# Moving GpSimd's split of q and k, a head's v and three small roots in a two-layer attention kernel, and dropping one copy

## Chip, cores and metric

The kernel runs on one core of a Trainium2 chip. The metric is the device time of one execution in microseconds. The kernel before took 1783.67 us, the median of three runs (1782.86 to 1784.68).

## What is computed

Two post-norm layers act on x of 8 sequences by 512 positions by 128. Cut to what matters here, the first one is:

```
q, k, v = heads(x @ Wq.T + bq), heads(x @ Wk.T + bk), heads(x @ Wv.T + bv)      # 16 heads of 8
q, k, v = project(q), project(k), project(v)     # y * tanh(c|y|) / (c|y| + eps), by head
q = q * sigmoid(radial)
dist  = arccosh(1 + 2 * (|q|^2 + |k|^2 - 2 q.k) / ((1 - |q|^2) * (1 - |k|^2))) / c
out   = softmax(-dist / sqrt(8)) @ v
x1    = layernorm(x + out @ Wo.T + bo + x @ Wb.T + bb)
x1    = layernorm(x1 + (silu(x1 @ Wg.T) * (x1 @ Wu.T)) @ Wd.T)
```

The arccosh is computed as a logarithm of u plus roots of u, and exp of it gives the weights. The second layer (attention over the 8 sequences at each position, then a gated FFN of width 512) runs after the first and is not touched by the change.

## The kernel before

The 4096 rows are 32 tiles of 128. The attention of the first layer is cut into 32 groups, each of 4 heads of one sequence (512 by 512 scores a head). One function `segments` (L259) writes the same sequence of steps for every engine. Step i (`body(eng, i, has)`) works on several things at once: group i is at its roots and logarithms, group i+1 at its scores, group i-1 at exp and the product with v, tiles i+5 to i+8 are being prepared, tiles i-5 to i-7 being finished. `has(o)` says whether step i has a tile or group i+o. Steps 8 to 23 are one hardware loop, the others are loops of their own or written out. Engines run their own queues in order and meet at semaphores only.

**ScalarE** (`body`, L827), step i: `head_root` of the four heads of group i (heads 0 and 1 take two roots each, L752 and L754; heads 2 and 3 take one, L757, and wait for VectorE's v). After head 1's roots come three tiny roots: `norm_root(i+7)` (L761, waits for the sums of squares of tile i+7) and two `variance_root` (L783), for which `layernorm_ffn(i-7)` and `layernorm_attention(i-6)` wait. Copies of the spread reciprocals (L766) lie between. Then exp of group i-1 (L778, four heads), tanh, half of a silu, and `head_log` of group i (L772, four heads; the first waits for the first half of the product with v of group i-1, since it overwrites w).

**VectorE** (`body`, L1480), step i: `project_to_ball(i+6)` (writes y_hat, L1267, and v_hat), `layernorm_ffn(i-7)` (L1396, L1398), `layernorm_attention(i-6)` (L1376, writes y1), then for j = 0 to 3 `head_r(i+1, j)` (four instructions at L1307, each 512 columns) and `head_u(i+1, j)` (two at L1324). Between them lie `copy_y1_turned` (L1382), `ball_norms(i+6)`, `norm_newton(i+7)` and others. The end of the step is `stats_b`, `head_v(i+1, 2)` (L1333, one instruction over 2048 columns with u as both inputs), `add_bias(i+8)`, `copy_attention_turned(i-5)` (L1359), `stats_a(i-5)` (L1363 first), `sum_squares(i+8)` (L1229, waits for GpSimd's y_sq), `head_v(i+1, 3)`.

**GpSimd** (`body`, L1098), step i: `add(i, j)` issues a DMA that adds u to v in SBUF (L1039, 1 MB, once the head's roots are done); between the four of them `square_y(i+7)` (L991), `residual(i+8)` (L986), `square_yhat(i+6)` (L995). After the fourth: `keep_y1(i-6)` (L1050, copies y1 into the residual array), `hidden(i-6)` (L1057, waits for VectorE's half of the silu), `split_rows(i+6)` (L1010 to L1019: ten short instructions that split y_hat in three bf16 parts and spread them), `split_scalars(i+6)` (L1027 to L1034: seven) and `gather_v(i)` (L1046).

**TensorE** (`body`, L520), step i: spread reciprocals and scores of head 0 of group i+1, then `turn_y1(i-6)`, `ffn_up`, `ffn_gate` (these wait for y1 and for L1382), scores of head 1, then `weigh(i-1)` (L433, 32 matmuls, the product with v), then scores of heads 2 and 3 and the rest.

**SyncE** issues the transposing loads of a group's rows (L342) and the loads of x.

Of the kernel before, what the change touches and what calls it, by code (L numbers as in the profile page):

```python
# [31 lines left out]
ALU = mybir.AluOpType  # L32
# [30 lines left out]
def emit(nc, x, w_qkvb, b_qkv, w_o, b_o, b_b, curvature, radial, w_gate, w_up, w_down,  # L63
         w_qkv1, b_qkv1, b_q1, w_o1, b_o1, pos_emb, w1, w2, h1, h2, w3, ffn_scales, s3, out):
    with ExitStack() as ctx:
# [88 lines left out]
        def part(tensor, start, shape):  # L154
# [74 lines left out]
            x_loaded xt_ps xt_ev qkvb_ps qkvb_ev xres_ready ysq_ready m_ready n0_ready newton sn_ready th_ready  # L229
            ball_chain yhat_ready yhsq_ready scal_ready vp_ready rb_ready split_chain qk_ready  # L230
            turned_0 turned_1 recip_q_ps recip_q_ev score_ps r_done u_done v_done roots_done added_0 added_1 added_2 added_3 ln_done e_done pv_done first_root vg_ready ot_ev o_ps o_ev
            rz_done on_ready ont_ps ont_ev wo_ps ya_done bna_done mva_ready rsta rsta_ready y1_ready y1_copied y1t_ps y1t_ev
            up_ps up_ev gate_ps silu_done gate_tanh passed h_ready down_ps yb_done bnb_done mvb_ready rstb rstb_ready x1_ready stored setup_small
            l_on l_ont_ps l_ont_ev l_wo_ps l_sum l_stat l_var l_root l_inv l_y1 l_kept l_y1t_ps l_y1t_ev
            l_up_ps l_gate_ps l_tanh l_sums_inverted l_gated l_hidden l_down_ps
# [34 lines left out]
        def segments(eng, prologue, body, last_front, last_rest):  # L270

            def run(i, at):
                body(eng, i, lambda offset: 0 <= at + offset < (TILES if offset > -5 else LAST))

            prologue(eng)
            for first, last in ((0, 0), (1, 1), (2, 4), (5, 5), (6, 6), (7, 7), (8, TILES - 9), (TILES - 8, TILES - 8),
                                (TILES - 7, TILES - 7), (TILES - 6, TILES - 3), (TILES - 2, TILES - 2), (TILES - 1, TILES - 1), (TILES, TILES),
                                (TILES + 1, TILES + 1), (TILES + 2, TILES + 2)):  # L280
                if first == TILES + 1:
                    last_front(eng)
                if first == last:
                    run(first, first)
                else:
                    with eng.Fori(first, last + 1) as i:
                        run(i, first)
            last_rest(eng)
# [452 lines left out]
        def _(act):  # L741
# [85 lines left out]
            def body(act, i, has):  # L827
                for j in range(GH):
                    if has(0):
                        head_root(i, j)  # L830
                    if j == 1 and has(7):
                        norm_root(i + 7)
                    if j == 1 and has(-6):
                        variance_root(i - 6, *NORM_A)
                    if j == 1 and has(-7):
                        variance_root(i - 7, *NORM_B)
                    if has(1) and j < 3:
                        keep_recip_q(i + 1, j)
                if has(-1):
                    with act.If(general > 0):  # L840
                        need(act, "guarded", 4 * i, alone=True)
                    for j in range(GH):
                        head_exp(i - 1, j)
                if has(7):
                    tanh(i + 7)
                if has(-6):
                    silu(i - 6)
                for j in range(GH):
                    if has(0):
                        head_log(i, j)  # L850
# [126 lines left out]
        def _(pool):  # L977
# [67 lines left out]
                need(pool, "pv_done", 2 * n, alone=True)  # L1045
                nc.gpsimd.tensor_copy(VG[:], VP[:, ds((n // QT) % 3 * QT, QT), ds(g * GH, GH), :]).then_inc(S["vg_ready"], 1)  # L1046

            def keep_y1(k):
                need(pool, "y1_ready", k + 1, alone=True)
                nc.gpsimd.tensor_copy(XR[:, k, :], Y1[:]).then_inc(S["y1_copied"], 1)  # L1050

            def hidden(k):

                need(pool, "silu_done", k + 1, alone=True)
# [43 lines left out]
            def body(pool, i, has):  # L1098
                if has(0):
                    add(i, 0)  # L1100
                if has(-1) and has(7):
                    square_y(i + 7)
                if has(0):
                    add(i, 1)
                if has(8):
                    residual(i + 8)
                if has(0):
                    add(i, 2)
                if has(6):
                    square_yhat(i + 6)  # L1110
                if has(0):
                    add(i, 3)
                if has(-6):
                    keep_y1(i - 6)
                if has(-6):
                    hidden(i - 6)
                if has(6):
                    split_rows(i + 6, i + 1)
                if has(6):
                    split_scalars(i + 6)  # L1120
                if has(0):
                    gather_v(i)

# [67 lines left out]
        def _(dve):  # L1191
# [58 lines left out]
            def project_to_ball(k, before):  # L1250

                base = [k * 7]

                def link(ins):
                    base[0] += 1
                    ins.then_inc(S["ball_chain"], 1)
                    dve.wait_ge(S["ball_chain"], base[0])

                dve.wait_ge(S["sn_ready"], k + 1)
                link(nc.vector.reciprocal(RD[:], NRM[:, 5, :]))  # L1260
                dve.wait_ge(S["th_ready"], k + 1)
                link(nc.vector.tensor_tensor(RT[:], TH[:], RD[:], ALU.mult))

                link(nc.vector.tensor_tensor(RT[:, 0:NH], RT[:, 0:NH], RAD2, ALU.mult))
                need(dve, "split_chain", k * 7)
                y3 = Y[:, k % 2, :].rearrange("p (h d) -> p h d", d=HD)
                nc.vector.tensor_tensor(YH[:].rearrange("p (h d) -> p h d", d=HD), y3[:, 0:2 * NH],  # L1267
                                        RT[:, 0:2 * NH].unsqueeze(2).to_broadcast([P, 2 * NH, HD]),
                                        ALU.mult).then_inc(S["yhat_ready"], 1)
                if before is not None:  # L1270
                    need(dve, "vg_ready", before)
                nc.vector.tensor_tensor(VP[:, k % (3 * QT), :, 0:HD], y3[:, 2 * NH:3 * NH],
                                        RT[:, 2 * NH:3 * NH].unsqueeze(2).to_broadcast([P, NH, HD]),
                                        ALU.mult).then_inc(S["vp_ready"], 1)

            def ball_norms(k):

                base = [k * 7 + 3]

                def link(ins):  # L1280
                    base[0] += 1
                    ins.then_inc(S["ball_chain"], 1)
                    dve.wait_ge(S["ball_chain"], base[0])

                dve.wait_ge(S["yhsq_ready"], k + 1)
                link(nc.vector.tensor_reduce(N2[:, 0, :], YH2[:].rearrange("p (h d) -> p h d", d=HD), AX.X, ALU.add))
                nc.vector.tensor_scalar(SS[:, 0, :], N2[:, 0, 0:NH], 0.25, None, ALU.mult)
                link(nc.vector.tensor_copy(SS[:, 1, :], N2[:, 0, NH:2 * NH]))
                link(nc.vector.tensor_scalar(N2[:, 1, :], SS[:, 0:2, :].rearrange("p s h -> p (s h)"), -1.0, 1.0, ALU.mult, ALU.add))
                link(nc.vector.tensor_scalar(N2[:, 2, :], N2[:, 1, :], TINY, FLOOR, ALU.add, ALU.max))  # L1290
                nc.vector.reciprocal(SS[:, 2, :], N2[:, 2, 0:NH]).then_inc(S["scal_ready"], 1)
                nc.vector.reciprocal(RB[:, k % (3 * QT), :], N2[:, 2, NH:2 * NH]).then_inc(S["rb_ready"], 1)
# [67 lines left out]

            def stats(k, src, dst, st, ps_sem, y_sem, bn, mv):
                need(dve, ps_sem, k + 1)
                nc.vector.tensor_tensor(dst[:], PB, XR[:, k, :], ALU.add).then_inc(S[y_sem], 1)  # L1363
                need(dve, y_sem, k + 1)
                nc.vector.bn_stats(st[:, 0:6], dst[:]).then_inc(S[bn], 1)
                need(dve, bn, k * 2 + 1, alone=True)
                nc.vector.bn_aggr(st[:, 6:8], st[:, 0:6]).then_inc(S[bn], 1)
                need(dve, bn, k * 2 + 2)
                nc.vector.tensor_scalar(st[:, 8:9], st[:, 7:8], LN_EPS, None, ALU.add).then_inc(S[mv], 1)

            def layernorm_attention(k):
                dve.wait_ge(S["rsta"], k + 1)
                nc.vector.reciprocal(STA[:, 10:11], STA[:, 9:10]).then_inc(S["rsta_ready"], 1)
                dve.wait_ge(S["rsta_ready"], k + 1)
                need(dve, "y1_copied", k)
                nc.vector.tensor_scalar(Y1[:], YA[:], STA[:, 6:7], STA[:, 10:11], ALU.subtract,  # L1376
                                        ALU.mult).then_inc(S["y1_ready"], 1)

# [20 lines left out]
                                        ALU.mult).then_inc(S["x1_ready"], 1)  # L1399

            def stats_b(k):
                dve.wait_ge(S["y1_copied"], k + 1)
                stats(k, None, YB, STB, "down_ps", "yb_done", "bnb_done", "mvb_ready")

            def stats_a(k):
                dve.wait_ge(S["qkvb_ev"], k + 1)
                stats(k, None, YA, STA, "wo_ps", "ya_done", "bna_done", "mva_ready")

            def prologue(dve):
                chain = [0]  # L1410
# [69 lines left out]
            def body(dve, i, has):  # L1480
# [46 lines left out]
                    add_bias(i + 8)  # L1527
                if has(-5):
                    copy_attention_turned(i - 5)
                if has(-5):  # L1530
                    stats_a(i - 5)
                if has(8):
                    sum_squares(i + 8)
                if has(1):
                    head_v(i + 1, 3)

            X4 = XR[:, LAST:TILES, :]

# [281 lines left out]
```

## Time and profile before

| | us |
|---|---|
| median of three runs | 1783.67 |
| the profiled execution | 1781.04 |
| its span | 1779.2 |
| VectorE busy | 1408.4 (79%) |
| ScalarE busy | 1218.5 (68%) |
| TensorE matmul busy | 1135.2 (64%) |
| GpSimd busy | 615.9 (35%) |

The profiled execution lies 2.63 us below the median, and its span 1.84 us below its own time. In the 40 slices of the profile the first layer takes the first 27 or so; there VectorE and ScalarE are both at eight or nine tenths, TensorE at five or six with a granted clock between 0.5 and 0.8 of full speed, and the second layer takes the rest.

### The profile page before, as it was taken

The page shows a single profiled execution, that of the slowest core. Times are in us where ns is not written, and L with a number is a line of the kernel's source. Part 1 is how long each engine was busy: PE and PEld are TensorE (multiplying, and loading weights), DVE is VectorE, ACT ScalarE, POOL GpSimd, SP SyncE. Part 2 cuts the span into 40 slices and gives each one's busy share as a digit, 9 for nine tenths or more (in the row PEclk, how much of TensorE's full clock was granted, in tenths as well). Part 3 has the DMA queues.
Part 4 walks back from the last instruction along what each step waited for, and adds up shares of the span by engine and source line. Part 5 has one row for each costly group of instructions (what it writes and reads, how often), then busy time and mean ns, then how long its engine had stood idle before and what let it go on. Part 6 is the DMA issues. An engine that isn't in the chain of part 4 may idle for free. (4 is left out here: it accounts for less than half of the span.)

```text
span 1779.2 us, 19280 instructions
## 1 busy us (share of the span) xinstructions
PE 1135.2 (64%) x3756; PEld 483.7 (27%) x3756; DVE 1408.4 (79%) x2719; ACT 1218.5 (68%) x1049; POOL 615.9 (35%) x985
## 2 busy tenths in 40 slices
PE   2244655765666665666666657555604988988897
PEld 0001111222222222222222222222403454453534
DVE  5798888999899989999899988873485877869721
ACT  3469999998899888989898999996202323333231
POOL 4423323343333434344343411110164543624400
PEclk9997665666557566666556666767756998999999
DMA  1067867866676567756677578675000000000000
GB/s 36 16 123 155 158 117 149 153 123 130 134 143 131 111 126 152 143 113 118 134 143 142 113 145 161 119 142 126 0 0 1 1 0 12 0 1 12 0 12 12
DMA packets 101779, 160.54 MB, mean 90 GB/s; under 512 B 73440, under 2 KB 83936, under 8 KB 85344
## 3 DMA queue, kind: packets, MB, share of 16 engines
q0 software_dynamic: 18432, 134.23, 37.9%
q1 hardware_dynamic: 83296, 25.73, 7.5%
q8 instruction: 20, 0.33, 0.1%
q14 instruction: 31, 0.25, 0.0%
HBM read 6.84 MB, written 2.10 MB: 5 GB/s over the span
## 5 line engine op out<-in xcount | busy, mean ns | idle before, releaser
L1324 DVE SCALAR_TENSOR_TENSOR u<-scores,u 128x1024 f32<-128x1024 f32 x256 | 301.5, 1219 | 19.0 <-PE scores L421 9.7
L421 PE MATMUL scores<-op_qk 64*128 64x512 bf16 x512 | 206.4, 525 | 110.0 <-DVE u L1324 108.3
L1307 DVE TENSOR_SCALAR u<-recip_q_bc,recip_k 128x512 f32<-128x512 f32 x512 | 246.0, 542 | 24.5 <-DMA v<-u 15.4
L772 ACT ACTIVATE w<-v 128x2048 f32<-128x2048 f32 x128 | 234.0, 1898 | 23.0 <-PE bc_pv L433 22.6
L778 ACT ACTIVATE w<-w,curvature_sb 128x2048 f32<-128x2048 f32 x128 | 245.8, 1991 | 0.4
L1039 POOL DMA_DIRECT2D v<-u x128 | 115.1, 900 | 332.0 <-ACT u L754 227.5
L433 PE MATMUL bc_pv<-w,v_group 128*9 128x512 f32 x1024 | 217.6, 693 | 11.7 <-DVE recip_q_bc L1296 7.2
L648 PE MATMUL scores<-u,qk_rows 128*128 128x512 f32 x512 | 221.9, 595 | 0.4 <-DVE u L1627 0.4
L410 PE MATMUL bc_pv<-op_qk,sel_inv 64*128 64x512 bf16 x128 | 76.2, 595 | 114.7 <-ACT recip_q_bc L766 95.7
L1333 DVE SCALAR_TENSOR_TENSOR v<-u 128x2048 f32<-128x2048 f32 x64 | 148.3, 2318 | 0.3
L1057 POOL TENSOR_TENSOR silu_gate<-silu_gate,up 128x384 f32<-128x384 f32 x28 | 34.3, 1226 | 303.0 <-DVE silu_gate L1391 303.0
L648 PEld LDWEIGHTS scores<-u,qk_rows 128*128 128x128 f32 x512 | 97.9, 191 | 124.8 <-issue 122.6
L752 ACT ACTIVATE v<-u 128x2048 f32<-128x2048 f32 x64 | 122.3, 1911 | 8.4 <-DVE u L1324 8.1
L754 ACT ACTIVATE u<-u 128x2048 f32<-128x2048 f32 x64 | 122.3, 1910 | 2.0
L757 ACT ACTIVATE v<-v 128x2048 f32<-128x2048 f32 x64 | 122.4, 1915 | 0.9 <-DVE v L1333 0.9
L421 PEld LDWEIGHTS scores<-op_qk 64*128 64x128 bf16 x512 | 42.0, 110 | 233.3 <-DVE u L1324 130.0
L401 PE MATMUL wide<-w_qkvb_sb,x_t 128*128 128x512 f32 x64 | 59.7, 1032 | 57.6 <-DVE x_t L1219 57.6
L433 PEld LDWEIGHTS bc_pv<-w,v_group 128*9 128x9 f32 x1024 | 43.3, 100 | 178.5 <-issue 144.3
L323 POOL TENSOR_TENSOR recip_q_bc<-w 128x1024 f32<-128x1024 f32 x20 | 76.6, 3867 | 37.5 <-issue 18.9
L317 POOL TENSOR_TENSOR recip_q_bc<-w 128x1024 f32<-128x1024 f32 x20 | 50.6, 2538 | 94.0 <-DVE w L1596 60.2
L469 PE MATMUL wide<-y_t,w_up_sb 128*128 128x128 f32 x168 | 46.0, 447 | 52.0 <-DVE y_t L1382 52.0
L904 ACT ACTIVATE u<-scores,qk_rows 128x512 f32<-128x512 f32 x32 | 22.0, 687 | 78.3 <-PE scores L648 78.2
(264 smaller groups left out, 2228.3 us busy)
## 6 DMA issues: line engine op xcount, KB each, us to landing
v<-u POOLq DMA_DIRECT2D x128, 1024.0 KB, 8.6
x_in<-in_x SPq DMA_DIRECT2D x32, 64.0 KB, 1.7
op_qk<-qk_rows SPq DMA_TRANSPOSE x128, 2.5
qk_rows<-in_h SPq DMA_DIRECT2D x2, 1024.0 KB
out_x<-x_res SPq DMA_DIRECT2D x8, 256.0 KB, 2.2
qk_rows<-in_w SPq DMA_DIRECT2D x3, 256.0 KB
w_qkvb_sb<-in_w_qkvb SPq DMA_DIRECT2D x1, 256.0 KB, 2.3
qk_rows<-in_pos_emb SPq DMA_DIRECT2D x16, 0.3 KB
```

The lines of the kernel that those rows point to most:

```text
L421: ins = nc.tensor.matmul(SC[half][:, c, :], OP[64 * e:64 * e + 64, p, 1, kt * P:(kt + 1) * P], OP[64 * e:64 * e + 64, p, 0, :], start=True ...
L433: ins = nc.tensor.matmul(BCPV[32 * j:32 * j + HD + 1, :], VG[:, kt, j, :], W[:, j, kt * SEQ:(kt + 1) * SEQ], start=(kt == 0), stop=(kt == ...
L648: ins = nc.tensor.matmul(FB[m], w[:, k, m * P:(m + 1) * P], src[:, half, k, :], start=(k == 0), stop=(k == 3))
L752: nc.scalar.activation(V[:, j, :], U[:, j, :], ACT.Sqrt).then_inc(S["first_root"], 1)
L754: nc.scalar.activation(U[:, j, :], U[:, j, :], ACT.Sqrt, bias=1.0).then_inc(S["roots_done"], 1)
L757: nc.scalar.activation(V[:, j, :], V[:, j, :], ACT.Sqrt).then_inc(S["roots_done"], 1)
L772: nc.scalar.activation(W[:, j, :], V[:, j, :], ACT.Ln, bias=0.0 if j in TWO_ROOTS else 1.0, scale=1.0 if j in TWO_ROOTS else 2.0).then_inc ...
L778: nc.scalar.activation(W[:, j, :], W[:, j, :], ACT.Exp, scale=NEGS2 if j in TWO_ROOTS else NEGS).then_inc(S["e_done"], 1)
L1039: nc.gpsimd.dma_start(V[:, j, :], U[:, j, :], accum_op=ALU.add).then_inc(S[f"added_{j}"], 16)
L1307: ins = nc.vector.tensor_scalar(U[:, j, kt * SEQ:(kt + 1) * SEQ], RAS[:, j, :], RB[:, (b % 3) * QT + kt, ds(g * 4 + j, 1)], 1.0 / EPS, ALU ...
L1324: nc.vector.scalar_tensor_tensor(u, SC[half][:].rearrange("p a b -> p (a b)"), 0.0, u, ALU.max, ALU.mult).then_inc(S["u_done"], 1)
L1333: nc.vector.scalar_tensor_tensor(V[:, j, :], U[:, j, :], 1.0, U[:, j, :], ALU.add, ALU.mult).then_inc(S["v_done"], 1)
```

## The change

- GpSimd's `split_rows` of a tile moves from the end of step i (tile i+6) to the place behind `add(i+1, 0)` in the next step; written for step i it is now tile i+5, behind `add(i, 0)` and ahead of `square_y(i+7)`. `split_scalars` of the same tile moves behind `add(i, 2)`. `residual(i+8)` moves behind `add(i, 3)`.
- VectorE's `project_to_ball` waits only for the first three of the seven counted steps of the previous tile's split, and a second wait, in `ball_norms`, holds the scalars until the fifth.
- ScalarE's three small roots move from behind head 1's roots to behind head 3's.
- VectorE's `head_v(i+1, 3)` moves ahead of `stats_a` and `sum_squares`.
- `keep_y1` goes: `stats_b` adds y1 from where it was computed, and two waits for the copy go with it.
- One loop of four steps is cut into one written-out step and a loop of three.

```diff
@@ segments
-                                (TILES - 7, TILES - 7), (TILES - 6, TILES - 3), (TILES - 2, TILES - 2), ...
+                                (TILES - 7, TILES - 7), (TILES - 6, TILES - 6), (TILES - 5, TILES - 3), (TILES - 2, TILES - 2), ...
@@ ScalarE body
                     if has(0):
                         head_root(i, j)
-                    if j == 1 and has(7):
+                    if j == 3 and has(-7):
+                        variance_root(i - 7, *NORM_B)
+                    if j == 3 and has(-6):
+                        variance_root(i - 6, *NORM_A)
+                    if j == 3 and has(7):
                         norm_root(i + 7)
-                    if j == 1 and has(-6):
-                        variance_root(i - 6, *NORM_A)
-                    if j == 1 and has(-7):
-                        variance_root(i - 7, *NORM_B)
@@ GpSimd
-            def keep_y1(k):
-                need(pool, "y1_ready", k + 1, alone=True)
-                nc.gpsimd.tensor_copy(XR[:, k, :], Y1[:]).then_inc(S["y1_copied"], 1)
@@ GpSimd body
                 if has(0):
                     add(i, 0)
+                if has(-1) and has(5):
+                    split_rows(i + 5, i)
                 if has(-1) and has(7):
                     square_y(i + 7)
                 if has(0):
                     add(i, 1)
-                if has(8):
-                    residual(i + 8)
                 if has(0):
                     add(i, 2)
+                if has(-1) and has(5):
+                    split_scalars(i + 5)
                 if has(6):
                     square_yhat(i + 6)
                 if has(0):
                     add(i, 3)
-                if has(-6):
-                    keep_y1(i - 6)
+                if has(8):
+                    residual(i + 8)
                 if has(-6):
                     hidden(i - 6)
-                if has(6):
-                    split_rows(i + 6, i + 1)
-                if has(6):
-                    split_scalars(i + 6)
                 if has(0):
                     gather_v(i)
@@ project_to_ball
-                need(dve, "split_chain", k * 7)
+                need(dve, "split_chain", k * 7 - 4)
@@ ball_norms
+                need(dve, "split_chain", k * 7 - 2)
@@ stats
-                nc.vector.tensor_tensor(dst[:], PB, XR[:, k, :], ALU.add).then_inc(S[y_sem], 1)
+                nc.vector.tensor_tensor(dst[:], PB, src, ALU.add).then_inc(S[y_sem], 1)
@@ layernorm_attention
-                need(dve, "y1_copied", k)
@@ stats_b, stats_a
-                dve.wait_ge(S["y1_copied"], k + 1)
-                stats(k, None, YB, STB, "down_ps", "yb_done", "bnb_done", "mvb_ready")
+                dve.wait_ge(S["y1_ready"], k + 1)
+                stats(k, Y1[:], YB, STB, "down_ps", "yb_done", "bnb_done", "mvb_ready")
-                stats(k, None, YA, STA, "wo_ps", "ya_done", "bna_done", "mva_ready")
+                stats(k, XR[:, k, :], YA, STA, "wo_ps", "ya_done", "bna_done", "mva_ready")
@@ VectorE body
                 if has(-5):
                     copy_attention_turned(i - 5)
+                if has(1):
+                    head_v(i + 1, 3)
                 if has(-5):
                     stats_a(i - 5)
                 if has(8):
                     sum_squares(i + 8)
-                if has(1):
-                    head_v(i + 1, 3)
```

## Rows read from the trace of the kernel before

**Rows 1.** Windows: three stretches, from one step's first root to another's.

```profile
core 0: us, PE busy (x) PEld busy (x) DVE busy (x) ACT busy (x) POOL busy (x), PEclk, DMA share, GB/s
88.50:366.70 278.20, 157.57 (x491) 42.20 (x491) 247.69 (x452) 247.27 (x178) 95.10 (x211) 0.70 0.73 140
366.70:987.80 621.10, 396.35 (x1377) 155.55 (x1376) 565.79 (x1174) 552.33 (x426) 242.35 (x475) 0.63 0.66 131
987.80:1185.30 197.50, 124.64 (x467) 50.32 (x467) 166.33 (x299) 191.85 (x138) 39.06 (x61) 0.66 0.73 141
```

**Rows 2.** Timeline of VectorE, one middle step: start, length, line, [idle before, releaser].

```profile
625.17 2.29 DVE L1333 SCALAR_TENSOR_TENSOR v<-u 128x2048 f32<-128x2048 f32 x1
...
629.38 0.29 DVE L1363 TENSOR_TENSOR ya<-small,x_res 128x128 f32<-128x128 f32 x1 [1.06 <-PE small L458]
...
630.45 0.54 DVE L1229 TENSOR_REDUCE norms<-y_sq 128x48 f32<-128x384 f32 x1
630.91 2.48 DVE L1333 SCALAR_TENSOR_TENSOR v<-u 128x2048 f32<-128x2048 f32 x1
...
635.00 0.15 DVE L1396 RECIPROCAL stats_b<-stats_b 128x1 f32<-128x1 f32 x1
...
636.76 1.80 DVE L1307 TENSOR_SCALAR u<-recip_q_bc,recip_k 128x512 f32<-128x512 f32 x4 [0.35 <-issue]
...
649.88 2.55 DVE L1307 TENSOR_SCALAR u<-recip_q_bc,recip_k 128x512 f32<-128x512 f32 x4
...
661.80 2.29 DVE L1333 SCALAR_TENSOR_TENSOR v<-u 128x2048 f32<-128x2048 f32 x1
...
673.41 1.76 DVE L1307 TENSOR_SCALAR u<-recip_q_bc,recip_k 128x512 f32<-128x512 f32 x4 [0.35 <-issue]
```

**Rows 3.** Timeline of ScalarE, the same stretch.

```profile
649.58 7.31 ACT L772 ACTIVATE w<-v 128x2048 f32<-128x2048 f32 x4 [2.37 <-PE bc_pv L433]
...
658.30 1.91 ACT L752 ACTIVATE v<-u 128x2048 f32<-128x2048 f32 x1
...
692.55 1.91 ACT L752 ACTIVATE v<-u 128x2048 f32<-128x2048 f32 x1
```

**Rows 4.** Timeline of GpSimd: the split, first and last of ten, and the step's start.

```profile
614.93 0.58 POOL L1010 CAST qk_rows<-y_hat 128x256 f32 x1
...
619.43 0.48 POOL L1019 COPY qk_rows<-qk_rows  x1
...
628.64 0.81 POOL L991 TENSOR_TENSOR y_sq<-y_qkv 128x384 f32 x1 [1.38 <-DVE x_res L1225]
...
630.47 0.76 POOL L986 TENSOR_TENSOR x_res<-x_in,b_ob_sb 128x128 f32 x1
...
662.74 0.87 POOL L1039 DMA_DIRECT2D v<-u  x1 [2.87 <-ACT u L754]
```

**Rows 5.** Timelines of GpSimd and VectorE where residual meets v.

```profile
777.10 2.89 POOL L986 TENSOR_TENSOR x_res<-x_in,b_ob_sb 128x128 f32 x1
...
777.37 2.32 DVE L1333 SCALAR_TENSOR_TENSOR v<-u 128x2048 f32<-128x2048 f32 x1
```

**Rows 6.** Timelines of GpSimd and VectorE in the prologue: a cast beside a square.

```profile
27.58 0.40 POOL L1010 CAST qk_rows<-y_hat 128x256 bf16<-128x256 f32 x1 [5.63 <-DVE y_hat L1267]
...
27.63 0.62 DVE L1463 TENSOR_TENSOR y_hat_sq<-y_hat 128x256 f32<-128x256 f32 x1
```

**Rows 7.** Waits of VectorE for GpSimd's y_sq, all steps: us, times.

```profile
  POOL y_sq L991: 12.2, 6
```

**Rows 8.** Timelines of ScalarE, VectorE and TensorE in a late step.

```profile
1053.48 1.91 ACT L752 ACTIVATE v<-u 128x2048 f32<-128x2048 f32 x1
...
1064.39 1.92 ACT L757 ACTIVATE v<-v 128x2048 f32<-128x2048 f32 x1
...
1065.31 1.68 DVE L1307 TENSOR_SCALAR u<-recip_q_bc,recip_k 128x512 f32<-128x512 f32 x4 [1.07 <-DMA v<-u]
...
1071.82 7.14 PE L433 MATMUL bc_pv<-w,v_group 128*9 128x512 f32 x32
```

More of the change, by code:

```diff
@@ L231, in emit @@
             turned_0 turned_1 recip_q_ps recip_q_ev score_ps r_done u_done v_done roots_done added_0 added_1 added_2 added_3 ln_done e_done pv_done first_root vg_ready ot_ev o_ps o_ev
-            rz_done on_ready ont_ps ont_ev wo_ps ya_done bna_done mva_ready rsta rsta_ready y1_ready y1_copied y1t_ps y1t_ev
+            rz_done on_ready ont_ps ont_ev wo_ps ya_done bna_done mva_ready rsta rsta_ready y1_ready y1t_ps y1t_ev
             up_ps up_ev gate_ps silu_done gate_tanh passed h_ready down_ps yb_done bnb_done mvb_ready rstb rstb_ready x1_ready stored setup_small
@@ L278, in segments @@
             for first, last in ((0, 0), (1, 1), (2, 4), (5, 5), (6, 6), (7, 7), (8, TILES - 9), (TILES - 8, TILES - 8),
-                                (TILES - 7, TILES - 7), (TILES - 6, TILES - 3), (TILES - 2, TILES - 2), (TILES - 1, TILES - 1), (TILES, TILES),
+                                (TILES - 7, TILES - 7), (TILES - 6, TILES - 6), (TILES - 5, TILES - 3), (TILES - 2, TILES - 2), (TILES - 1, TILES - 1), (TILES, TILES),
                                 (TILES + 1, TILES + 1), (TILES + 2, TILES + 2)):
```

## The prediction

> **What bounds the kernel now.** I read the windows first, to cut the run into stretches. Steps 8 to 24 fill 621.1 us, 36.54 us each; the eight steps ahead of them take 34.8 us each and the six behind 32.9 [rows 1]. In the middle VectorE is busy 565.8 of 621.1 us and ScalarE 552.3. Then the timelines of one middle step. VectorE runs almost without a gap; its one wait worth naming is 1.06 us for the output projection ahead of ya [rows 2]. ScalarE does stop: its first logarithm comes 2.37 us late, for TensorE's product with v [rows 3]. That product sits behind the up, gate and scores matmuls, which wait for VectorE's y1, y_t and u. So the middle is a loop through three engines, and two spans describe it:
>
> - from VectorE's r of head 0 (R0 below) to ScalarE's next first root it takes 21.54 us (636.76 to 658.30) or, where the product runs faster, 19.14 (673.41 to 692.55) [rows 2, 3];
> - from R0 to v of head 2 VectorE takes 25.04 us [rows 2], so this v begins 3.5 or 5.9 us after the first root.
>
> Clock everything from the first root of a step, t = 0. VectorE reaches R0 at about 15.0 or 17.4, and 15.0 + 21.54 or 17.4 + 19.14 both give 36.5, the step. Whatever moves R0 against the first root moves the step by as much. That is the test for every part.
>
> **What the change gives.** v of head 3 now covers the 1.06 us wait before ya. The copy of y1 leaves GpSimd; R0 beside it takes 1.80 and 1.76 against 1.68 late in the run where none touches it [rows 2, 8]: 0.1. The split leaves the place beside r of head 2, which takes 2.55 [rows 2] against 1.68: at most 0.87, but `hidden` stays there and `gather_v` moves up to where the split's cast was, so I take 0.15 and keep 0 to 0.87. v of head 3 loses the residual beside it (2.48 against 2.29): 0.1 on average, bounds 0 and 0.19. VectorE's own work and waits would then fill 36.54 - 1.06 - 0.35 = 35.1 us. The removed waits for the copy cost nothing before: the copy was done long ahead of the sum that reads it. The wait of y_hat for the split's third step, and of the scalars for its fifth, lie by my clock 3 us or more behind their releasers in the order below: nothing, as long as y_sq, which is later than the first, is waited for anyway. The cut loop costs one more written-out step: nothing that these rows show, 0 to 1 us in all. Nothing is queued at SyncE for it either: the next sequence's rows are turned most of a step after the split now ends.
>
> **What it costs in the middle.** GpSimd does `square_y` (0.81) now behind the whole `split_rows`. The ten instructions take 4.93 us (614.93 to 619.86) [rows 4]; beside no r they may take 4.5. Add(0) is issued 4.44 after the first root and takes 0.87 [rows 3, 4], so the split starts at 5.3. Without anything in the way y_sq would be there at 5.3 + 4.5 + 0.1 + 0.81 = 10.7. But this is just where VectorE does its two v, both inputs in SBUF. A residual that began 0.27 us before such a v took 2.89 us instead of 0.76, to 0.3 us beyond the end of v [rows 4, 5]: v holds GpSimd. That casts are in this too I read off the prologue, where a two-input square beside a 0.40 us cast took 0.62 for 256 columns [rows 6]; v over 2048 columns takes only 2.29, so most of that was waiting. With the v of head 2 at 3.25 (25.04 less 0.25, less 21.54) and that of head 3 about 3.1 us later, GpSimd gets some two split instructions in before the second v ends at 8.7, has about 3.4 us of split left with its own small gaps, and is done with y_sq at 13.0. In the faster case v of head 2 is at 5.65, v of head 3 ends at 11.2, 2.9 us of split are left, and y_sq is there at about 15.0. VectorE, having done stats_a, arrives at 9.8 and 12.3. It stands 3 us before the sum of squares, in place of the 1.06 that went. Such a wait for y_sq exists already, 12.2 us in 6 steps [rows 7], with no split ahead.
>
> From the sum's start to R0 VectorE takes 6.31 less the v of 2.48 that is no longer between: 3.83 [rows 2]. New step: 13.0 + 0.1 + 3.83 + 21.54 = 38.5, or 15.0 + 0.1 + 3.83 + 19.14 = 38.1. I take 38.3: 1.76 more than 36.54, times 17 is **30 us**. ScalarE's norm root waits for the same sum and holds exp behind it, but exp comes ahead of R0 and its logarithm waits for TensorE after R0 anyhow: nothing more. GpSimd's queue behind y_sq slips too: add(1) and add(2) to 13 and 14, add(3) to about 18. The r that needs head 2's add back comes 13.1 us after R0 (649.88) [rows 2], at 30, some 16 us behind its issue, and the others stand alike: nothing, while r of the next group is this late. The scalars' split and y_hat's square now lie beside R0: 0 to 0.5 a step, the lower end taken, since one such square already lay on this path.
>
> The Trainium skill ("SBUF — State Buffer", Who interferes with whom) says that the one that issues first gets the shared ports for its whole instruction. The residual began first and still came out last [rows 5]. By the rule one more GpSimd instruction would slip in before each v, y_sq would be up to 1 us earlier, and the sum would be up to 17 us lower.
>
> **What it costs late.** In the steps that prepare no tile the small roots decide. Root of head 3 ends at 1064.39 + 1.92 - 1053.48 = 12.8; two small roots behind it, at 0.1 each, end at 13.0. From the reciprocal that waits for them to R0 it is 1.76 (635.00 to 636.76) [rows 2]: R0 at 14.8, where it is at 11.8 now [rows 8]. The product with v starts 6.5 us after R0 [rows 8]. The step becomes 14.8 + 19.14 to 21.54, on average 35.1, against 32.9: 2.2 on 6 steps, **13 us** (bounds 1 and 3.0 a step, since in some of them exp, not R0, holds the product). In the middle the small roots end at 13 as well, but there y_sq is as late or later: counted already.
>
> **What it costs early.** In steps 1 to 7 the v's lie earlier and y_sq comes at about 10.7, later than it did by the whole split, while v of head 3 steps out of the way behind it by 2.3. No row prices the rest; between 0 and the middle's 1.76 I take 1.1, on seven steps **8 us**.
>
> Sum: 1781.04 + 30 + 13 + 8 = 1832. The profiled execution lies 2.6 us below the median; the sum is left at its own level.
>
> **Rivals.**
> 1. *v does not hold the split.* The copies and casts are short and may slip through, and only two-input instructions be held. For it: rows 5 show only a two-input one. Against: rows 6. Then y_sq is there at 11.1 (split 4.93), VectorE arrives at 9.8 or 12.3, the step is 11.1 + 0.1 + 3.83 + 21.54 = 36.6 or 12.3 + 3.83 + 19.14 = 35.3: 0.6 less on average, 10 us less in the middle. With 13 late and 4 early it ends at 1788, between same and slower, 1776 to 1797.
> 2. *VectorE's own work sets the step* (the other side). Place: the sum of squares. If the split gets done in VectorE's gaps before stats_a ends, at 9.8 or 12.3, nothing is waited for, and the step is 35.1: 1.4 times 17, 24 us gained. It decides from y_sq earlier than about 10 after the first root. If R0 stays out of reach of the late roots too (0 to 13 lost), 1757 to 1770; I give 1763. Against it: even unhindered the split ends later than that in the slower case.
> 3. *More is lost than that.* The scalars' split and the square cost R0 their 0.5, v waits for a split instruction twice, and TensorE's longer pauses leave it at the lower of its clocks, so that every step is the 21.54 kind: 39.0 in the middle, 42 us, 18 late, 12 early: 1853.
>
> That the change does not do what it says I can rule out but for one part: "beside v" is only true if v lets the split run.
>
> **Numbers.** My forecast 0.70; rival 1 0.13; rival 2 0.09; rival 3 0.08. A measurement of this kernel can tell about 0.2%, 3.6 us, from no change. Rival 1 gives 0.03 faster, 0.05 same, 0.05 slower; rival 2 is faster; of my forecast and rival 3 the low ends (little held) leave 0.02 for same. Faster 0.12, same 0.07, slower 0.81. My own case ranges from 1808 (two more split instructions slip through, 17 us, and the late steps lose 1 us each, 7) to 1848 (0.5 more at R0 in 17 steps, 3.0 late, 3 early); the range reaches down to rival 1's middle and up to 1850, and leaves out rival 2, half of rival 1 and half of rival 3, 0.2 together.
>
> **What would show it.** In the changed profile, right if: VectorE's sum of squares (L1229 now) is idle about 3 us before it in the middle, released by GpSimd's y_sq; the wait before ya is gone; some split instructions take over 2 us beside v; R0 comes 17 to 19 us after the first root in the middle and 14.8 late; the middle step is over 38 us. Wrong if the split instructions beside v keep their 0.3 to 0.7 us, if the middle step is under 36.5, or if the product with v starts sooner than 6 us after R0.

## The result, and the profile after

The changed kernel takes 1835.07 us, the median of four runs (1833.30 to 1835.58); the kernel before took 1783.26 beside it. The ratio is 1.0286, 95% interval 1.0272 to 1.0300: slower by 52 us. The profiled execution took 1834.98 us (span 1833.2), 53.9 more than that of before.

The windows view of the changed kernel, the stretches cut at the same first roots as in [rows 1]:

```profile
89.10:373.30 284.20, 155.48 (x492) 42.68 (x491) 240.35 (x455) 247.83 (x178) 96.08 (x191) 0.70 0.71 137
373.30:1031.20 657.90, 385.56 (x1374) 153.47 (x1375) 569.15 (x1170) 552.54 (x426) 269.26 (x458) 0.63 0.62 123
1031.20:1239.90 208.70, 126.08 (x471) 50.46 (x471) 165.92 (x301) 191.85 (x139) 46.21 (x73) 0.63 0.69 134
```

The early steps grew by 6.0 us, the middle by 36.8 (38.70 us a step for 36.54), the late ones by 11.2 (34.8 for 32.9). VectorE's and ScalarE's busy time in the middle is what it was, within 4 us: nearly all of the growth is waiting. Inside VectorE's sum r of head 0 takes 0.9 us a step more, and x_res (L1392) and r of heads 2 and 3 give 0.6 of it back. GpSimd is busy 27 us longer there, with fewer instructions. Who waits, for VectorE, from 380 to 1000 us and from 1020 to 1240 (us in total, times, longest):

```profile
DVE norms L1223 <- POOL y_sq L991: 42.1, 16, 4.2
...
DVE stats_b L1390 <- ACT stats_b L783: 26.9, 6, 6.4
```

The wait for the output projection ahead of ya is gone from the first list. One middle step of VectorE, then of GpSimd and ScalarE, to lay beside [rows 2, 3, 4]:

```profile
609.57 2.29 DVE L1328 SCALAR_TENSOR_TENSOR v<-u 128x2048 f32<-128x2048 f32 x1
...
612.64 2.28 DVE L1328 SCALAR_TENSOR_TENSOR v<-u 128x2048 f32<-128x2048 f32 x1
614.84 0.28 DVE L1358 TENSOR_TENSOR ya<-small,x_res 128x128 f32<-128x128 f32 x1
...
618.50 0.55 DVE L1223 TENSOR_REDUCE norms<-y_sq 128x48 f32<-128x384 f32 x1 [2.53 <-POOL y_sq L991]
...
622.60 2.73 DVE L1302 TENSOR_SCALAR u<-recip_q_bc,recip_k 128x512 f32<-128x512 f32 x4 [0.35 <-issue]
```

```profile
608.41 0.88 POOL L1039 DMA_DIRECT2D v<-u  x1 [8.32 <-ACT u L754]
609.17 0.53 POOL L1010 CAST qk_rows<-y_hat 128x256 f32 x1
609.90 2.50 POOL L1011 TENSOR_TENSOR split_r<-y_hat,qk_rows 128x256 f32<-128x256 f32 x1 [0.20 <-POOL qk_rows L1010]
612.65 2.53 POOL L1012 CAST qk_rows<-split_r 128x256 f32 x1 [0.26 <-POOL split_r L1011]
615.45 0.43 POOL L1014 TENSOR_TENSOR qk_rows<-split_r,qk_rows 128x128 f32 x1 [0.27 <-POOL qk_rows L1012]
...
617.64 0.83 POOL L991 TENSOR_TENSOR y_sq<-y_qkv 128x384 f32 x1
...
622.74 0.84 POOL L995 TENSOR_TENSOR y_hat_sq<-y_hat 128x256 f32<-128x256 f32 x1
...
624.14 0.90 POOL L986 TENSOR_TENSOR x_res<-x_in,b_ob_sb 128x128 f32 x1
```

```profile
603.97 1.91 ACT L752 ACTIVATE v<-u 128x2048 f32<-128x2048 f32 x1
...
636.02 7.31 ACT L772 ACTIVATE w<-v 128x2048 f32<-128x2048 f32 x4 [1.94 <-PE bc_pv L433]
...
644.73 1.91 ACT L752 ACTIVATE v<-u 128x2048 f32<-128x2048 f32 x1
```

The step runs from 603.97. Two split instructions, one of them a cast, fall beside the two v and take 2.5 us where they take 0.67 and 0.40 otherwise; y_sq ends at 618.47, 14.5 us after the first root, VectorE has been idle for 2.53, and R0 is at 18.6. From there to the next first root it is 22.1. In the steps whose v begins earlier (3.5 us after the root instead of 5.6) y_sq is there at 12.6 and R0 at 16.7.

In a late step, whose first root began at 1100.38 (ScalarE and VectorE), the root that layernorm_ffn waits for is the last thing ahead of R0:

```profile
1111.11 1.92 ACT L757 ACTIVATE v<-v 128x2048 f32<-128x2048 f32 x1
1112.92 0.20 ACT L783 ACTIVATE stats_b<-stats_b 128x1 f32<-128x1 f32 x1
```

```profile
1113.15 0.16 DVE L1390 RECIPROCAL stats_b<-stats_b 128x1 f32<-128x1 f32 x1 [6.39 <-ACT stats_b L783]
...
1114.42 1.67 DVE L1302 TENSOR_SCALAR u<-recip_q_bc,recip_k 128x512 f32<-128x512 f32 x4
```

R0 comes 14.0 us after that first root, where it came 11.8 after it in [rows 8].

### The profile page after: what moved, and what is told of

It reads as the page before. It is cut to its first block and busy times, and to the rows that moved or that the text cites. A ratio compares the mean times of both kernels' runs of the same rounds, so it can differ in the third digit from the quotient of the medians.

```text
span 1833.2 us, 19125 instructions
## 1 busy us (share of the span) xinstructions
PE 1125.2 (61%) x3756; PEld 483.3 (26%) x3756; DVE 1403.0 (77%) x2719; ACT 1219.4 (67%) x1049; POOL 649.9 (35%) x957
## 5 line engine op out<-in xcount | busy, mean ns | idle before, releaser
L1302 DVE TENSOR_SCALAR u<-recip_q_bc,recip_k 128x512 f32<-128x512 f32 x512 | 251.7, 553 | 10.9 <-issue 9.9
L433 PE MATMUL bc_pv<-w,v_group 128*9 128x512 f32 x1024 | 207.9, 676 | 8.8 <-DVE recip_q_bc L1291 7.2
L462 PE MATMUL small<-ident_f,y 128*128 128x128 f32 x28 | 13.3, 475 | 111.6 <-DVE y L1370 111.6
```

What stands on the lines that cost most here:

```text
L433: ins = nc.tensor.matmul(BCPV[32 * j:32 * j + HD + 1, :], VG[:, kt, j, :], W[:, j, kt * SEQ:(kt + 1) * SEQ], start=(kt == 0), stop=(kt == ...
L1302: ins = nc.vector.tensor_scalar(U[:, j, kt * SEQ:(kt + 1) * SEQ], RAS[:, j, :], RB[:, (b % 3) * QT + kt, ds(g * 4 + j, 1)], 1.0 / EPS, ALU ...
```

## The experiments

**e1. The square first.** The changed kernel with two blocks of GpSimd's body exchanged:

```diff
-                if has(-1) and has(5):
-                    split_rows(i + 5, i)
                 if has(-1) and has(7):
                     square_y(i + 7)
+                if has(-1) and has(5):
+                    split_rows(i + 5, i)
```

> The changed kernel with GpSimd's square_y moved ahead of split_rows, so that only the order of these two differs. My theory (the sum of squares waits because the square is queued behind the whole split, and so R0 comes late): the wait of VectorE for y_sq falls from 2.6 us to under 0.5 us a middle step, R0 comes at 14 to 16 us after the first root instead of 16.7 to 18.6, the middle step is 36.2 us, and with the late steps still 11 us slower than in the kernel before the whole takes 1791 us (1783 to 1800). Rival (it is the split beside v that costs, by holding v and then y_hat, whatever lies behind it): the time stays above 1815.

It took 1795.38 us, ratio 1.0062 (1.0041 to 1.0084). The middle step is 36.78 us, and 40 of the 52 us are back. The wait for y_sq is not in VectorE's list of the middle any more; the sum starts at 10.9 us after the first root (13.8 in the changed kernel) and R0 at 15.8 (17.9). These, and all R0 and "R0 to the next root" of the middle below, are means of steps 9 to 23. GpSimd and VectorE of one such step:

```profile
596.18 2.57 POOL L991 TENSOR_TENSOR y_sq<-y_qkv 128x384 f32 x1 [2.26 <-DVE x_res L1219]
598.71 0.39 POOL L1010 CAST qk_rows<-y_hat 128x256 f32 x1
```

```profile
595.79 2.28 DVE L1328 SCALAR_TENSOR_TENSOR v<-u 128x2048 f32<-128x2048 f32 x1
599.04 0.54 DVE L1223 TENSOR_REDUCE norms<-y_sq 128x48 f32<-128x384 f32 x1
```

Even here v holds the square for 2.57 us; it just ends 0.3 us before the sum wants it.

R0 to the next root does not come back: it is 20.9 us (21.2 in the changed kernel, 20.2 in e5 below, where the split stays). Yet r of head 0 takes 1.71 again. Here y_hat's square comes later, behind the scalars' split, VectorE waits for it in 7 steps, and the product with v begins 7.2 us after R0 on average (7.6 in the changed kernel, 6.6 in e5):

```profile
DVE n L1280 <- POOL y_hat_sq L995: 2.7, 7, 0.4
```

**e3. v with one input from SBUF.** The changed kernel, v replaced in the steps from 2 on (there `one_input` is true; TURN lies in PSUM). What v should be is left out:

```diff
-                nc.vector.scalar_tensor_tensor(V[:, j, :], U[:, j, :], 1.0, U[:, j, :], ALU.add,
-                                               ALU.mult).then_inc(S["v_done"], 1)
+                other = TURN[:].unsqueeze(1).to_broadcast([P, QT, SEQ]) if one_input else U[:, j, :].rearrange("p (k q) -> p k q", k=QT)
+                nc.vector.scalar_tensor_tensor(V[:, j, :].rearrange("p (k q) -> p k q", k=QT), U[:, j, :].rearrange("p (k q) -> p k q", k=QT), 1.0, other, ALU.add,
+                                               ALU.max if one_input else ALU.mult).then_inc(S["v_done"], 1)
```

> The changed kernel with a v that reads one input from SBUF and the other from PSUM, of the same 2048 columns (the product is replaced by a maximum with what lies in a PSUM bank; what v should be is left out, from step 2 on). My theory (v with both inputs in SBUF holds GpSimd's casts and copies): the split's instructions that lie beside v take 0.4 to 0.7 us instead of 2.5, y_sq is there at 10.7 to 11.1 us after the first root instead of 12.6 to 14.5, the middle step is 36.7 us, and the whole takes 1801 us (1795 to 1808). Rival (GpSimd is slow there for another reason, its own waits or the DMA issue ahead): no change, 1835.

It took 1800.05 us, ratio 1.0092 (1.0066 to 1.0118). GpSimd and VectorE:

```profile
595.23 0.53 POOL L1010 CAST qk_rows<-y_hat 128x256 f32 x1
595.96 0.67 POOL L1011 TENSOR_TENSOR split_r<-y_hat,qk_rows 128x256 f32<-128x256 f32 x1 [0.20 <-POOL qk_rows L1010]
596.88 0.40 POOL L1012 CAST qk_rows<-split_r 128x256 f32 x1 [0.26 <-POOL split_r L1011]
```

```profile
595.65 2.29 DVE L1329 SCALAR_TENSOR_TENSOR v<-u,turn 128x2048 f32<-128x2048 f32 x1
```

v is as long as ever and the split runs through beside it. y_sq ends at 10.5 us after the first root in 14 of the steps 9 to 23 (11.3 in the other), wherever v lies, and R0 is at 15.7. The middle step is 36.96 us. So the loss of the middle has two halves that only act together: the square queued behind the split (e1), and v holding the split (e3). Undoing the first gives 33 us of the 37 back there, undoing the second 30.

**e4. The split alone.** The kernel before, with the split's rows behind add(0), its scalars behind add(2), VectorE's two waits and the cut loop; everything else as before.

```diff
+                if has(-1) and has(5):
+                    split_rows(i + 5, i)
...
+                if has(-1) and has(5):
+                    split_scalars(i + 5)
...
-                if has(6):
-                    split_rows(i + 6, i + 1)
-                if has(6):
-                    split_scalars(i + 6)
```

> The kernel before with nothing but the split moved (rows behind add(0), scalars behind add(2), VectorE's two waits fitted to it); v of head 3, the small roots and the copy of y1 stay as they were. My theory: y_sq is there at 11.2 to 13 us, VectorE waits 2 us for it, and since v of head 3 stands behind the sum it slips too, so R0 comes at 17.7 to 19.4 us, the middle step is 39.8 us, the late steps are as before, and the whole takes 1848 us (1838 to 1860): more than the whole change. Rival (the move of the split costs little and the loss comes from the roots and v of head 3): under 1800.

It took 1816.11 us, ratio 1.0176 (1.0145 to 1.0208): a miss by 32 us for my number, and for the rival too. y_sq at 12.4 and R0 at 18.4 came as expected. What did not: the middle step is 37.56 us, not 39.8, since R0 to the next first root takes 19.2 in each of the steps 8 to 23, never the longer kind. TensorE in three of these steps (us, PE busy, granted clock, DMA share, GB/s) and, for comparison, in the changed kernel's step above:

```profile
518.60:523.60 5.00, 5.00 (x31) 1.00 0.98 179
556.20:561.20 5.00, 5.00 (x31) 1.00 0.99 181
593.70:598.70 5.00, 5.00 (x31) 1.00 0.98 180
```

```profile
630.70:635.70 5.00, 5.00 (x24) 0.63 0.94 179
```

The first half of the product with v ran at 2.4 GHz here each time; 9 of the 17 middle steps of the kernel before and 7 of the changed one are of the longer kind. The clock is one part of the 32 us. Another is that r of head 0 takes 1.70 us here where it takes 2.73 in the changed kernel, with residual beside it.

The early steps lost 16.3 us, more than the 6.0 of the whole change. There v of head 3 still stands behind the late sum, and exp starts 17.3 us after the first root, for 14.1. The late sum also holds the norm root, which still lies ahead of the roots of heads 2 and 3. What ScalarE waits for, from 100 to 380 us:

```profile
ACT norms L761 <- DVE norms L1229: 18.3, 7, 3.1
...
ACT v L757 <- DVE v L1334: 0.9, 2, 0.6
```

So v ahead, the small roots last, or both, save the early steps once the square is late. No run moves one of them alone beside the moved split.

**e2, e8: the rest of the changed kernel.** e2 puts the three small roots back behind head 1's where `has(8)` is false (the first of its three lines is shown); e8 moves `residual` behind `hidden`.

```diff
-                    if j == 3 and has(-7):
+                    if j == (3 if has(8) else 1) and has(-7):
```

> The changed kernel with the small roots behind head 1's again in the steps from 24 on, where no tile is loaded any more, and behind head 3's in all others. My theory (R0 of the late steps waits for these roots): R0 goes back from 14.0 to about 12 us after the first root there, the late steps from 34.8 to about 33, and the whole takes 1824 us (1821 to 1828); VectorE's wait of 26.9 us for the root of stats_b goes. Rival (the late steps are longer because GpSimd's adds slipped or the product with v is slower): 1835, within 3.

e2 took 1829.66 us (ratio 1.0257, 1.0229 to 1.0285), 5.4 less, and outside the expected 1821 to 1828. The late steps went from 34.8 to 32.8 us each, 12 us in all, as expected; but one step that I had not thought of, 24, still makes a norm root and waited for its sum behind head 1's roots: 41.0 us for 35.2.

```profile
1007.32 0.20 ACT L783 ACTIVATE stats_a<-stats_a 128x1 f32<-128x1 f32 x1 [4.38 <-DVE stats_a L1364]
1009.12 0.24 ACT L761 ACTIVATE norms<-norms 128x48 f32<-128x48 f32 x1 [1.60 <-DVE norms L1223]
```

> The changed kernel with residual behind hidden, so that it no longer lies beside r of head 0. My theory (the 1 us that R0 to the next first root takes more than forecast is r of head 0 slowed by GpSimd, about half by y_hat's square and half by residual): the four r of head 0 take 2.3 us instead of 2.75, R0 to the next first root takes 19.8 or 21.8 us, the middle step is 0.4 us shorter, and the whole takes 1828 us (1824 to 1833), unless residual then slows r of head 2 as much. Rival (the 1 us comes from TensorE's clock): R0 to the first root stays at 20.2 and 22.2, 1835.

e8 took 1830.10 us (1.0267, 1.0245 to 1.0290). The four r of head 0 take 2.14 us instead of 2.73, R0 to the next root 19.6 in the shorter kind, for 20.2, and the middle step 38.30. So in the changed kernel the part of the loop that was longer than forecast is r of head 0, and residual beside it is 0.6 us of that. The rest, 2.14 for the 1.78 of before, stays with y_hat's square beside it; no run takes that away alone, but e5 and e10 below show that the square there can cost 1.0 us.

**e5, e6, e9, e10: the change without the move of the split.**

> The changed kernel with GpSimd's order of before (rows and scalars of tile i+6 at the end of the step, residual behind add(1)) and VectorE's wait of before for the whole split; v of head 3 first, small roots last and the dropped copy stay. My theory: VectorE's own work sets the middle step again, less the 1.06 us wait and some 0.2 us of contention, 35.3 us; the late steps keep the 11 us that the small roots cost; the whole takes 1773 us (1766 to 1783). Rival (v of head 3 holds square_y, which now falls beside it, and the sum of squares waits as in the changed kernel): a middle step of 36.5 us or more, 1795 us.

> The kernel of e5 with the small roots behind head 1's again in the steps from 25 on, where no norm root is left. My theory: the late steps give back their 11 to 12 us, without the 6 us that one step lost in e2 (there step 24 still had a norm root, which waited for its sum): 12 us less than e5, 1761 us (1754 to 1771), the fastest so far. Rival (the late steps are set by something that e5 and e6 share): the same as e5.

> The kernel of e6 with one of the two variance roots (the one that layernorm_ffn waits for, ready long before) behind head 2's root instead of behind head 3's. In e5 VectorE still waits 0.8 us a middle step for these roots. My theory: layernorm_ffn's 0.6 us is then done within that wait, the middle step goes from 35.9 to 35.4 us, and the whole takes 1765 us (1761 to 1770). Rival (the wait is only shifted to the other root, and ScalarE loses the 0.1 us): no change from e6.

> The kernel of e5 with all three small roots where the kernel before has them, behind head 1's roots; v of head 3 stays ahead of the sum of squares. It prices small roots last in the middle. My theory: the norm root now waits for a sum that comes 10 to 12 us after the first root, and the roots of heads 2 and 3 and their adds wait behind it; exp begins at 16.6 to 18.8 us instead of 14.6 to 17, but the product with v still waits for R0, which loses its 0.8 us wait; the middle step is 35.5 to 36.5 us, the late steps are back at 33, and the whole takes 1770 us (1762 to 1785), that is, last place for the roots gains nothing here. Rival (it is needed once v of head 3 is first): a middle step of 37 us or more, 1795 us.

e6 is e5 with `j == (3 if has(7) else 1)` in all three lines; e9 differs from e6 in one:

```diff
-                    if j == (3 if has(7) else 1) and has(-7):
+                    if j == (2 if has(7) else 1) and has(-7):
```

| | us | ratio (95%) | middle step | late step | R0 middle / late |
|---|---|---|---|---|---|
| e5, split stays | 1778.77 | 0.9979 (0.9969 to 0.9988) | 35.95 | 34.1 | 15.7 / 13.9 |
| e6, and roots early in the late steps | 1773.90 | 0.9949 (0.9934 to 0.9963) | 35.94 | 33.2 | 15.9 / 12.0 |
| e9, and one root behind head 2's | 1766.92 | 0.9917 (0.9902 to 0.9931) | 35.58 | 33.1 | 15.5 / 11.9 |
| e10, split stays, roots where before | 1777.82 | 0.9974 (0.9961 to 0.9987) | 36.16 | 33.3 | 14.4 / 11.9 |

The steps of the table are the stretches of [rows 1] divided by their counts; R0 is in us after the first root. e6 was expected at 1754 to 1771 and is outside of it: it gave 4.9 us of the 12. e5 is faster than before, but by less than forecast: its middle step is 35.95, not 35.3. VectorE now meets the last small roots, 0.8 us a step:

```profile
DVE stats_b L1389 <- ACT stats_b L783: 12.9, 16, 0.9
```

e9 takes two thirds of that wait out, by doing layernorm_ffn while the other root is made. Its middle step is 0.4 us shorter, and it is the fastest of all, 0.8% ahead of the kernel before. What is left of the wait in the same stretch:

```profile
DVE stats_a L1367 <- ACT stats_a L783: 4.2, 15, 0.3
```

e10 says what the last place is worth in the middle: there ScalarE waits 39.7 us in 16 steps for VectorE's statistics (for 12.9 that VectorE waits in e5), exp begins 1.4 us later, and yet the step is only 0.2 us longer, since R0 is 1.4 us earlier. That earlier R0 is lost again behind R0: y_hat's square now lies beside r of head 0 (2.64 us for 1.67), and R0 to the next root takes 21.6 for 20.2. Last place gains 3.6 us in the middle and loses 5.0 late, as a whole nothing that can be told from none (1778.77 and 1777.82).

**e7, e11.** e7 is e1 with e6's roots.

> The kernel of e1 (square_y ahead of split_rows) with the small roots behind head 1's from step 25 on. My theory: 1795 less 12, 1783 us (1779 to 1788), the kernel before's time. Rival (e2's gain of only 5.5 us is all that these roots are worth): 1790.

1790.49 us (1.0043, 1.0031 to 1.0056), 4.9 less than e1, where 12 was expected and 5.5 was the rival's. Its late steps gave 6.0 us (33.6 each), not 11. That differs from e2 (12 us) and agrees with e5 to e6 (5.5 us). The late stretch of e2, then of e7, as the windows view gives it:

```profile
1035.79:1232.35 196.56, 124.29 (x467) 49.40 (x467) 162.74 (x292) 192.46 (x138) 44.56 (x73) 0.69 0.74 142
992.41:1193.96 201.55, 129.16 (x468) 51.36 (x467) 166.47 (x298) 192.45 (x138) 44.43 (x73) 0.64 0.73 139
```

ScalarE is busy 192 us in these six steps, here as before and after the change [rows 1], so no place for the small roots brings them below 32.1 us each. e2 leaves ScalarE 4.1 us idle, e7 9.1, of which it waits 7.3 for the product with v; TensorE's granted clock over the stretch is 0.69 in e2 and 0.64 in e7. The places of the roots are the same in both from step 25 on, and R0 comes 12.0 and 11.9 us after the first root. So what an earlier R0 is worth late depends also on the length of the product. Why the clock differs stays open.

e11 is the kernel before without `keep_y1`.

> The kernel before with nothing but the copy of y1 dropped. My theory: 0.1 us a middle step less at r of head 0, 1.7 us in all, not to be told from no change (-4 to +1 us). Rival (the sum that now reads y1 itself costs or gains more): over 4 us either way.

1779.84 us (0.9982, 0.9970 to 0.9994): 3 us or so, inside what was expected and just clear of no change.

## Why the prediction held

**What bounds the kernel.** The prediction rests on one rule: whatever moves R0 against the first root moves the step by as much. That R0 and R0 to the next root add up to the step is so by their definition and shows nothing; the rule is that the second stays when the first moves. It held in e1 (against the changed kernel R0 2.1 us earlier, the rest 0.2 shorter) and in e2's late steps (1.9 earlier, the rest 0.2 shorter). It did not hold in e4 (against the kernel before R0 2.0 later, the rest 1.1 shorter), in e10 (against e5 R0 1.4 earlier, the rest 1.4 longer), or in the late steps of e6 and e7 (against e5 and e1 R0 1.9 and 2.0 earlier, the rest 1.0 longer in both). What lies beside r of head 0 (e10), TensorE's clock (e4) and, late, ScalarE's own 192 us of work (e7) go into the rest. In the changed kernel itself R0 is 1.6 later and the rest 0.9 longer than before.

**How the two spans go together** was read wrongly. An early R0 does not go with a long span and a late one with a short span: in [rows 2, 3] the step from 658.30 has R0 at 15.1 and 19.14 behind it, 34.25 us in all. A short span makes R0 late in the step after it, not in its own, and the middle of the kernel before has steps of about 34.3 (15.1 + 19.1), 36.6 (17.5 + 19.1), 37.1 (15.6 + 21.5) and 38.5 us (17.5 + 21.1). Steps 9 to 23 of the changed kernel take about 37.1 (16.9 + 20.2), 38.8 (18.6 + 20.2) or 40.9 us (18.6 + 22.3), and only two of the fifteen, of 38.8, are near the forecast's 38.5 and 38.1. The mean came out because short and long spans are about equally many, 10 and 7 of the 17, a mix that the prediction took over from the kernel before without a reason. In e4 the mix came out otherwise; that it stayed here was luck.

**The middle, forecast 38.3 us a step, measured 38.70.** By its steps: y_sq at 13.0 or 15.0, measured 12.4 to 13.1 or 14.5; VectorE's wait 3 us, measured 2.6 on average; from the sum's start to R0 3.83, measured 4.1; R0 to the next root 19.14 or 21.54, measured 20.2 or 22.2. The last is the term that was mis-sized: beside R0 now lie y_hat's square and the residual, I had taken the lower end, nothing, of 0 to 0.5 us, and r of head 0 went from 1.8 to 2.73. I had not counted the residual there at all, which the diff puts behind add(3), so that my upper bound was too low too; e8 measured its share, 0.6 us. That made 37 us of 30. e1 and e3 show both halves of the mechanism, and rival 1 (v does not hold the split) is out: a cast took 2.53 us. The whole came within 3 us of the sum in part because late and early were forecast 2 us too high each, against the 7 that the middle was too low.

**The rule of the Trainium skill** ("SBUF — State Buffer", Who interferes with whom), that the first to issue keeps the shared ports, does agree with the split's instructions. In the changed kernel the second of them, where it begins 0.1 to 0.4 us ahead of v, takes its 0.67 us and v takes 2.4 to 2.7 us instead of 2.28, while an instruction that begins with v or after it waits for v's end. The residual of [rows 5], which began first and lost, remains the other way, though another one in the kernel before, begun 0.23 us ahead of v (104.44), took 0.78 us and v 2.71. So the recorded start alone does not tell which of the two waits. y_sq came 0.3 to 0.5 us earlier than I had it, not up to 1 us, so the sum that left the rule out was the nearer one.

**Late, forecast 13 us, measured 11.2.** R0 at 14.8 forecast, 13.9 on average measured: the 1.76 us from the reciprocal to R0 was taken from a middle step; here it is 1.27 (1113.15 to 1114.42). In the middle step y_hat's square slows x_res by 0.28 of that, and the gap ahead of R0 is 0.35 for 0.14. e2 gave the whole of it back.

**Early, forecast 8 us, measured 6.0,** an estimate between bounds, with y_sq at 10 to 11.5 us in six of the steps 1 to 7 and 12.6 in the last, for the 10.7 forecast.

**What the change gives** came as small as expected: 1.06 us for the wait, and at r of heads 2 and 3 0.08 and 0.15 us. e11 gives the copy 3 us, more than the 1.7 I had for it and within its interval. The step of rival 2 (VectorE's own work, 35.1 us) was not reached in any run; nearest are e9 with 35.58 and e5 with 35.95, with the split left where it was and no wait for y_sq. Of rival 3 one condition came, and larger than its 0.5 us: what now lies beside R0 costs 0.9. Its clock did not happen, 10 of 17 products began at full clock (8 before), and the middle step of 38.70 lies between the forecast's 38.3 and its 39.0.

The same two terms, the mix of clocks and what lies beside R0, made the forecast of e4 miss by 32 us: I had taken both for granted, and both move with the schedule.

## What to carry to other kernels

- Before moving a block ahead of a short instruction on an in-order engine, ask who waits for the short one. Here 5 us of split went ahead of a 0.8 us square that closes the loop; the exchange of two blocks (e1) was worth 40 us.
- A place is only free for another engine if the instruction there lets it run. Here VectorE's v with both inputs in SBUF held a cast and two-input instructions of GpSimd until its end, and v with one input from PSUM did not (e3).
- A span of a loop is only a constant while nothing in it changes: before calling a gain at one end a gain of the step, ask what will lie beside the other instructions of the span, and which engine is nearly full (ScalarE late, e7).
- A tiny instruction that others wait for (a root of one column) should not stand last behind long ones only to shorten their path; look which of several is ready early and who wants it first (e9).

## What the runs showed of the hardware

- v over 2048 columns: 2.28 us whether its second input is in SBUF or in PSUM, but GpSimd's cast beside it 2.53 us in the one case and 0.40 to 0.53 in the other.
- TensorE's granted clock over the first five microseconds of the product with v was 1.00 in each of e4's steps 8 to 23, 0.54 in [rows 2]'s step of the kernel before (643.7 to 648.7) and 0.63 in the changed one's step above. A kernel with a longer wait had the better clock, and R0 to the next root was 19.2 instead of 20.3 us on average. Over the steps 9 to 23 that is 16 us, half of what e4 lost less than forecast. Why the clock was granted there, no run shows.
